# A residual input placed in PSUM by ScalarE's copies, in place of two identity matmuls on TensorE, in an adapter and mixture-of-experts kernel

## The chip, the cores and the metric

One Trainium2 chip, all 8 of its cores. Each core runs the same program on its own eighth of the batch, and the cores exchange nothing. The metric is device time in microseconds of the slowest core, so a core that is not the slowest can lose time at no cost until it becomes the slowest.

## What is computed

Two residual blocks follow each other. x is (64, 32, 128): 64 batch rows of 32 tokens with 128 channels. The first block gives each batch row the adapter of its language (10 languages, inner width 32), adds x to what the adapter gives, normalises over the channels, scales by gamma, shifts by beta, and is added to x again. The second is a mixture of 8 experts and a shared expert of width 512. Cut to what matters:

```python
def _L0_cond_ref(hidden_states, language_ids, W1, b1, W2, b2, gamma, beta):
    w1 = W1[language_ids]
    w2 = W2[language_ids]
    h = jnp.einsum('bsh,bha->bsa', hidden_states, w1) + b1[language_ids][:, None, :]
    h = jax.nn.relu(h)
    adapted = jnp.einsum('bsa,bah->bsh', h, w2) + b2[language_ids][:, None, :]
    x = hidden_states + adapted
    mean = jnp.mean(x, axis=-1, keepdims=True)
    var = jnp.mean(jnp.square(x - mean), axis=-1, keepdims=True)
    normed = (x - mean) * jax.lax.rsqrt(var + LN_EPS)
    return normed * gamma[language_ids][:, None, :] + beta[language_ids][:, None, :]

def _L1_cond_ref(h, gating_probs, shared_gate_prob, Wg, Wu, Wd, Sg, Su, Sd):
    g = jnp.einsum('bsd,edf->ebsf', h, Wg)
    u = jnp.einsum('bsd,edf->ebsf', h, Wu)
    expert_outs = jnp.einsum('ebsf,efd->ebsd', jax.nn.silu(g) * u, Wd)
    expert_output = jnp.einsum('be,ebsd->bsd', gating_probs, expert_outs)
    shared = jnp.einsum('bsf,fd->bsd', jax.nn.silu(h @ Sg) * (h @ Su), Sd)
    sg = shared_gate_prob[:, :, None]
    return (1.0 - sg) * expert_output + sg * shared

x = x + _L0_cond_ref(x, itok_B_0_8, ...)
x = x + _L1_cond_ref(x, fside_Bx8_0, condB_sharedgateprob[:, None], ...)
```

## The kernel before, in words

A core has 8 batch rows, 256 tokens (N), in TT = 2 blocks of 128. There are two parts: a front, in which the adapter block is worked out once, and a main loop over 9 experts in 18 half groups, which fills the rest of the span. No scheduler sets an order. Each engine has its own list of instructions, written by hand, and counters (semaphores) with `wait_ge` tie the lists together; each engine runs its list strictly in order.

**Loads.** SyncE issues all loads but one on one queue, in the order in which they are needed: `small` (x with channels on the partitions, W1, the gates, b1, the language numbers; L205), `w2` (W2 and b2; L206, called w_in in the profile, which drops numbers from names), then gate and up weights of expert 1, of expert 0, the down weights of expert 0, and so on (L209, L212). The tables of beta and gamma come on ScalarE's queue (L247).

**The front on TensorE.** 16 filler matmuls on a constant run first (L436, `busy(WARM)`). When `small` has landed, the hidden layer of the adapters of all languages is worked out at once, 320 rows in KA = 3 banks `hid_ps` (L443, `hidden`); a second matmul subtracts a huge number from every row that does not belong to a token's language (L447, `push_away`, which needs `chosen` from VectorE), so that the relu leaves those at zero. ScalarE takes the relu of banks 0 and 2 (L254), VectorE that of bank 1 (L331). Then y, tokens on the partitions, is summed in two banks `y_ps`, one for each token block: first x itself, as x times an identity matrix (L459), then three products of the hidden rows with W2 (L469). These are float32 matmuls, each of which the profile shows as two passes.

```python
            pe.wait_ge(s_ident, 1)
            for t in range(TT):
                nc.tensor.matmul(y_ps[t][:, 0:D], x_in[:, t * P:(t + 1) * P], ident[:, :], start=True, stop=False)
            pe.wait_ge(s_w2, 16)
```

The product i waits for its relu: `s_hid` for i = 0 and 2, `s_hid_mid` for i = 1 (L462 to L467).

**After y.** VectorE takes mean and variance (L340 to L345), GpSimd the power -0.5 (L242, `rstd`), VectorE `centered` = (y - mean) times gamma (L349), VectorE and ScalarE the diagonal matrices of rstd (L353, L289), and TensorE multiplies `centered` by them (L490), which turns the result back to channels on the partitions and adds it to x and beta already summed there (L482, L483). While TensorE waits, 8 filler matmuls run (`busy(FILL)`). gamma for each token comes from a matmul (L477), and ScalarE copies it to `gamma_tok` (L284).

**ScalarE's order around this.** warm-up of the table (L249), the two relus (L254), then the first half of the rounding of expert 1's gate weights (L264, `weight_high(1, 0)`, which waits for their load, `s_gu[1]`), then `gamma_tok` (L284), the second half (L264), the diagonal (L289), and x2T (L291, L293). So `gamma_tok`, and through it `centered` and L490, stand behind a load of 512 KB.

Of the kernel before, what the change touches and what calls it, by code (L numbers as in the profile page):

```python
# [12 lines left out]
P = 128  # L13
# [5 lines left out]

def adapter_moe(nc, small, w2, tables, gate_up, down, outT):  # L20

# [34 lines left out]
    with ctx:  # L56
# [15 lines left out]
        small_in = sb("small_in", [P, small.shape[1]])  # L72
        x_in, w1_in, gates_in, b1_in, lang_bits, shared_in = (small_in[:, a:z] for a, z in zip(at, at[1:]))
        w2_in = sb("w2_in", [P, KA, D])
        tables_in = sb("tables_in", [P, 2, D])
# [48 lines left out]

        s_small = sem("s_small")
        s_w2 = sem("s_w2")
        s_tables = sem("s_tables")
# [75 lines left out]
        @block.sync  # L203
        def _(sp):
            sp.dma_start(small_in[:, :], small).then_inc(s_small, 16)  # L205
            sp.dma_start(w2_in[:, :, :], w2).then_inc(s_w2, 16)  # L206

            def load_gate_up(e):
                sp.dma_start(gu_raw[:, e, :, :], gate_up[e]).then_inc(s_gu[e], 16)  # L209

            def load_down(e):
                sp.dma_start(dn_raw[:, e, :], down[e]).then_inc(s_dn[e], 16)  # L212

            load_gate_up(1)
            load_gate_up(0)
            load_down(0)
            for e in range(2, EX):
                load_gate_up(e)
                load_down(e - 1)
            load_down(EX - 1)  # L220

            sp.wait_ge(s_result, 1)
            sp.dma_start(outT, result[:, :]).then_inc(s_store, 16)
            sp.wait_ge(s_store, 16)
# [20 lines left out]
        def _(act):  # L245
            act.wait_ge(s_zero_tab, 1)
            act.dma_start(tables_in[0:L, :, :], tables).then_inc(s_tables, 16)  # L247
            act.wait_ge(s_neg_half, 1)
            nc.scalar.activation(warm[:, :], neg_half[:, 0:1], ACT.Silu)  # L249

            act.wait_ge(s_small, 16)
# [179 lines left out]
        def _(pe):  # L431
# [5 lines left out]

            busy(WARM)

            pe.wait_ge(s_small, 16)  # L440
# [15 lines left out]
            push_away(2)  # L456
            pe.wait_ge(s_ident, 1)
            for t in range(TT):
                nc.tensor.matmul(y_ps[t][:, 0:D], x_in[:, t * P:(t + 1) * P], ident[:, :], start=True, stop=False)  # L459
            pe.wait_ge(s_w2, 16)  # L460
            for i in range(KA):
# [6 lines left out]
                for t in range(TT):  # L468
                    mm = nc.tensor.matmul(y_ps[t][:, 0:D], hid[:, i, t * P:(t + 1) * P], w2_in[:, i, :],  # L469
                                          start=False, stop=i == KA - 1)  # L470
                    if i == KA - 1:
                        mm.then_inc(s_y, 1)

            pe.wait_ge(s_tables, 16)
            pe.wait_ge(s_onehot, 1)
# [103 lines left out]

INPUTS = ["small", "w2", "tables", "gate_up", "down"]  # L580

# [39 lines left out]
```

## Time and profile before

| What | Value |
|---|---|
| median of 3 runs | 58.22 us (58.06 to 59.48) |
| the profiled execution's own time | 58.09 us |
| its span, slowest core (core 4) | 56.6 us |
| spans of the 8 cores | 55.5 to 56.6 us |
| TensorE, matmuls busy | 52.2 us, 92% of the span |
| VectorE busy | 40.7 us, 72% |
| ScalarE busy | 32.7 us, 58% |
| GpSimd busy | 2.7 us, 5% |

The time is 1.5 us longer than the span, for what lies before the first and after the last instruction. Engine names in the rows: PE is TensorE's matmuls, PEld its weight loads, DVE VectorE, ACT ScalarE, POOL GpSimd, SPq the queue of SyncE that issues DMAs. Matmuls overlap, so a group's busy time is a little longer than what it adds to the chain.

### The profile page before, as it was taken

How to read it: one execution, taken by the hardware profiler on the slowest of the kernel's cores; microseconds unless marked ns; L12 is line 12 of the kernel's file. 1: busy time of each engine (PE TensorE's matmuls, PEld its weight loads, DVE VectorE, ACT ScalarE, POOL GpSimd, SP SyncE). 2: the span in 40 equal slices, each digit the busy share in tenths (PEclk: the TensorE clock that was granted, in tenths of full speed). 3: DMA queues.
4: the chain of work that ended last, by engine and by line, in shares of the span. 5: the costliest groups of instructions: out<-in, count | busy, mean ns of one | idle time of the engine just before them, and what ended most of it. 6: DMA issues, size and time to landing. Idle time of an engine off the chain costs nothing.

```text
span 56.6 us, 1261 instructions; the slowest of 8 cores (55.5 to 56.6 us)
## 1 busy us (share of the span) xinstructions
PE 52.2 (92%) x367; PEld 47.7 (84%) x367; DVE 40.7 (72%) x87; ACT 32.7 (58%) x64; POOL 2.7 (5%) x12
## 2 busy tenths in 40 slices
PE   2998999999999999999999999999999999999900
PEld 2664799967899999999999999999999999997700
DVE  0204464679548998899899699899699999299130
ACT  0073081645874695675986855987939957734000
POOL 3720000400000000000000000000000000000000
PEclk9999999999999999999999999999999999999999
DMA  0499799998798999999400000000000000000002
GB/s 0 47 294 293 180 327 307 287 356 264 240 214 323 409 361 327 290 367 316 184 29 12 0 0 0 0 0 0 0 0 0 0 0 12 0 6 0 0 0 93
DMA packets 3050, 7.83 MB, mean 138 GB/s; under 512 B 346, under 2 KB 612, under 8 KB 3044
## 3 DMA queue, kind: packets, MB, share of 16 engines
q1 hardware_dynamic: 3024, 7.74, 45.7%
q8 instruction: 3, 0.05, 0.3%
q14 instruction: 3, 0.02, 0.1%
q10 hardware_dynamic: 20, 0.01, 0.1%
HBM read 7.62 MB, written 0.13 MB: 137 GB/s over the span
## 4 chain that ended last, share of the span: by engine, by line
PE 86%; DMA 7%; issue 1%; DVE 1%; DVEq 0%
PE down_ps L541 14%; PE gate_ps L494 7%; PE gate_ps L495 7%; PE gate_ps L496 7%; DMA small_in<-in_small 7%; PE up_ps L494 6%; PE up_ps L496 6%; PE up_ps L495 6%; PE down_ps L494 4%; PE down_ps L496 4%; PE down_ps L495 4%; PE gate_ps L504 3%; PE gate_ps L443 3%; PE up_ps L515 3%; PE gate_ps L436 2%; PE gate_ps L469 1%
## 5 line engine op out<-in xcount | busy, mean ns | idle before, releaser
L260 ACT ACTIVATE silu<-gate_ps 128x512 f32<-128x512 f32 x18 | 10.8, 598 | 9.0 <-PE gate_ps L496 8.6
L369 DVE TENSOR_TENSOR h<-up_ps,silu 128x512 f32<-128x512 f32 (+1 forms) x18 | 12.1, 673 | 4.5 <-ACT silu L260 2.9
L365 DVE TENSOR_TENSOR gu_lo<-gu_raw,gu_hi 128x512 fp32r<-128x512 f32 x16 | 10.9, 686 | 0.0
L494 PE MATMUL gate_ps<-x2T_hi,gu_hi 128*128 128x256 f32 x32 | 10.7, 334 | 0.0
L264 ACT ACTIVATE gu_hi<-gu_raw 128x512 fp32r<-128x512 f32 x16 | 9.8, 622 | 0.0
L541 PE MATMUL down_ps<-h,dn_raw 128*128 128x256 f32 x36 | 9.2, 379 | 0.0
L495 PE MATMUL gate_ps<-x2T_hi,gu_lo 128*128 128x256 f32 x32 | 9.0, 280 | 0.0
L496 PE MATMUL gate_ps<-x2T_lo,gu_hi 128*128 128x256 f32 x32 | 8.9, 279 | 0.0
L496 PE MATMUL up_ps<-xs_lo,gu_hi 128*128 128x256 f32 x31 | 8.7, 281 | 0.0
L494 PE MATMUL up_ps<-xs_hi,gu_hi 128*128 128x256 f32 x31 | 8.7, 281 | 0.0
L495 PE MATMUL up_ps<-xs_hi,gu_lo 128*128 128x256 f32 x31 | 8.7, 279 | 0.0
L541 PEld LDWEIGHTS down_ps<-h,dn_raw 128*128 128x128 f32 x36 | 6.2, 190 | 0.5
L495 PEld LDWEIGHTS gate_ps<-x2T_hi,gu_lo 128*128 128x128 f32 x32 | 6.1, 190 | 0.2
L494 PEld LDWEIGHTS gate_ps<-x2T_hi,gu_hi 128*128 128x128 f32 x32 | 6.1, 189 | 0.2
L436 PE MATMUL gate_ps<-const-bfloat16-1.0 128*128 128x256 bf16 x28 | 5.2, 354 | 1.1 <-PEq L573 1.1
L388 DVE TENSOR_TENSOR h_lo<-h,h_hi 128x512 fp32r<-128x512 f32 x9 | 6.1, 683 | 0.0
L280 ACT ACTIVATE h_hi<-h 128x512 fp32r<-128x512 f32 x9 | 5.6, 623 | 0.9 <-DVE h L369 0.9
L496 PEld LDWEIGHTS gate_ps<-x2T_lo,gu_hi 128*128 128x128 f32 x32 | 6.1, 189 | 0.0
L496 PEld LDWEIGHTS up_ps<-xs_lo,gu_hi 128*128 128x128 f32 x31 | 5.8, 188 | 0.0
L494 PEld LDWEIGHTS up_ps<-xs_hi,gu_hi 128*128 128x128 f32 x31 | 5.8, 188 | 0.0
L495 PEld LDWEIGHTS up_ps<-xs_hi,gu_lo 128*128 128x128 f32 x31 | 5.8, 188 | 0.0
L494 PE MATMUL down_ps<-h_hi,dn_hi 128*128 128x256 f32 x18 | 5.2, 290 | 0.0
(92 smaller groups left out, 77.5 us busy)
## 6 DMA issues: line engine op xcount, KB each, us to landing
gu_raw<-in_gate_up SPq DMA_DIRECT2D x9, 512.0 KB, 12.7
dn_raw<-in_down SPq DMA_DIRECT2D x9, 256.0 KB, 14.6
small_in<-in_small SPq DMA_DIRECT2D x1, 329.5 KB, 3.7
w_in<-in_w SPq DMA_DIRECT2D x1, 192.0 KB, 4.0
outT<-result SPq DMA_DIRECT2D x1, 128.0 KB, 1.8
tables_in<-in_tables ACTq DMA_DIRECT2D x1, 10.0 KB
```

Source lines behind the costliest of these rows:

```text
L260: nc.scalar.activation(silu[:, g % NP, :], gate_ps[g % NP][:, :], ACT.Silu).then_inc(s_silu, 1)
L264: nc.scalar.activation(gu_hi[:, e - 1, m, :], gu_raw[:, e, m, :], ACT.Copy).then_inc(s_whi, 1)
L280: nc.scalar.activation(h_hi[:, n % NS, :], h[:, g % NH, :], ACT.Copy).then_inc(s_hhi, 1)
L365: nc.vector.tensor_tensor(gu_lo[:, e - 1, m, :], gu_raw[:, e, m, :], gu_hi[:, e - 1, m, :].bitcast(F32), ALU.subtract).then_inc(s_wlo, 1)
L369: nc.vector.tensor_tensor(h[:, g % NH, cols], up_bank(g, k)[:, cols], silu[:, g % NP, cols], ALU.mult).then_inc(s_h, 1)
L388: nc.vector.tensor_tensor(h_lo[:, n % NS, :], h[:, g % NH, :], h_hi[:, n % NS, :].bitcast(F32), ALU.subtract).then_inc(s_hlo, 1)
L436: nc.tensor.matmul(fill_ps[:, 0:N], filler[:, 0:P], filler, start=True, stop=True)
L443: nc.tensor.matmul(hid_ps[i][:, 0:N], small_in[:, N + i * P:N + (i + 1) * P], x_in, start=True, stop=False)
L494: nc.tensor.matmul(ps, a_hi, b_hi, start=first, stop=False)
L495: nc.tensor.matmul(ps, a_lo, b_hi, start=False, stop=False)
L496: return nc.tensor.matmul(ps, a_hi, b_lo, start=False, stop=last)
L541: mm = nc.tensor.matmul(down_ps[:, 0:N], dn_raw[:, e, d], h[:, g % NH, k * N:(k + 1) * N], start=g == 0 and k == 0, stop=g == G - 1 and k ...
```

## The change

x comes to the core a second time, as `xtok`, with tokens on the partitions (128 KB), by a DMA put between `small` and `w2` on SyncE's queue. After the 16 filler matmuls TensorE runs one short filler matmul into each of the two y banks, which leaves them in the state in which later matmuls add to what is there. ScalarE then copies the two blocks of x over them, before the relus. The two identity matmuls go; in their place TensorE waits for ScalarE's two copies (`s_base`), then adds the three products as before. The wait for the identity matrix moves behind y, to the next matmul that uses it.

```diff
-def adapter_moe(nc, small, w2, tables, gate_up, down, outT):
+def adapter_moe(nc, small, xtok, w2, tables, gate_up, down, outT):
...
+        xtok_in = sb("xtok_in", [P, TT, D])
...
+        s_xtok = sem("s_xtok")
+        s_warm = sem("s_warm")
+        s_base = sem("s_base")
...
             sp.dma_start(small_in[:, :], small).then_inc(s_small, 16)
+            sp.dma_start(xtok_in[:, :, :], xtok).then_inc(s_xtok, 16)
             sp.dma_start(w2_in[:, :, :], w2).then_inc(s_w2, 16)
...
             nc.scalar.activation(warm[:, :], neg_half[:, 0:1], ACT.Silu)
+
+            act.wait_ge(s_xtok, 16)
+            for t in range(TT):
+                act.wait_ge(s_warm, t + 1)
+                nc.scalar.activation(y_ps[t][:, 0:D], xtok_in[:, t, :], ACT.Copy).then_inc(s_base, 1)
 
             act.wait_ge(s_small, 16)
...
             busy(WARM)
+            for t in range(TT):
+                nc.tensor.matmul(y_ps[t][:, 0:D], filler[:, 0:P], filler[:, 0:D], start=True, stop=False).then_inc(s_warm, 1)
 
             pe.wait_ge(s_small, 16)
...
             push_away(2)
-            pe.wait_ge(s_ident, 1)
-            for t in range(TT):
-                nc.tensor.matmul(y_ps[t][:, 0:D], x_in[:, t * P:(t + 1) * P], ident[:, :], start=True, stop=False)
+            pe.wait_ge(s_base, TT)
             pe.wait_ge(s_w2, 16)
...
+            pe.wait_ge(s_ident, 1)
             pe.wait_ge(s_tables, 16)
...
+        arrays["xtok"] = a["x"][own].reshape(per * S // P, P, D).transpose(1, 0, 2)
```

TensorE's list in the front, before. up_ps1 and gate_ps2 are the two y banks, gate_ps0, gate_ps1 and up_ps0 the three banks of the hidden layer:

```order
L436 MATMUL gate_ps0<-const-bfloat16-1.0 128x256 x16
L443 MATMUL gate_ps0<-small_in 128x256 [waits s_small]
L443 MATMUL gate_ps1<-small_in 128x256
L447 MATMUL gate_ps0<-chosen,away 128x256 [waits s_away,s_chosen]
L447 MATMUL gate_ps1<-chosen,away 128x256
L443 MATMUL up_ps0<-small_in 128x256
L447 MATMUL up_ps0<-chosen,away 128x256
L459 MATMUL up_ps1<-ident,small_in 128x128 [waits s_ident]
L459 MATMUL gate_ps2<-ident,small_in 128x128
L469 MATMUL up_ps1<-w2_in,hid 128x128 [waits s_w2,s_hid]
L469 MATMUL gate_ps2<-w2_in,hid 128x128
L469 MATMUL up_ps1<-w2_in,hid 128x128 [waits s_hid_mid]
```

The same place with the change:

```order
L447 MATMUL gate_ps0<-const-bfloat16-1.0 128x256 x16
L451 MATMUL up_ps1<-const-bfloat16-1.0 128x128
L451 MATMUL gate_ps2<-const-bfloat16-1.0 128x128
L456 MATMUL gate_ps0<-small_in 128x256 [waits s_small]
L456 MATMUL gate_ps1<-small_in 128x256
L460 MATMUL gate_ps0<-chosen,away 128x256 [waits s_away,s_chosen]
L460 MATMUL gate_ps1<-chosen,away 128x256
L456 MATMUL up_ps0<-small_in 128x256
L460 MATMUL up_ps0<-chosen,away 128x256
L480 MATMUL up_ps1<-w2_in,hid 128x128 [waits s_base,s_w2,s_hid]
L480 MATMUL gate_ps2<-w2_in,hid 128x128
L480 MATMUL up_ps1<-w2_in,hid 128x128 [waits s_hid_mid]
```

Two matmuls have gone from between the hidden layer and the products, and two others stand behind the fillers, ahead of the wait for `small`; the first product now follows the last `push_away` directly.

ScalarE's list in the same stretch, before:

```order
L249 ACTIVATE warm<-neg_half 128x1 [waits s_neg_half]
L254 ACTIVATE hid<-gate_ps0,small_in 128x256 [waits s_small,s_hid_ps]
L254 ACTIVATE hid<-up_ps0,small_in 64x256 [waits s_hid_ps]
L264 ACTIVATE gu_hi<-gu_raw 128x512 [waits s_gu1]
L284 ACTIVATE gamma_tok<-up_ps2 128x256 [waits s_gamma_ps]
```

and with the change:

```order
L255 ACTIVATE warm<-neg_half 128x1 [waits s_neg_half]
L260 ACTIVATE up_ps1<-xtok_in 128x128 [waits s_xtok,s_warm]
L260 ACTIVATE gate_ps2<-xtok_in 128x128 [waits s_warm]
L265 ACTIVATE hid<-gate_ps0,small_in 128x256 [waits s_small,s_hid_ps]
L265 ACTIVATE hid<-up_ps0,small_in 64x256 [waits s_hid_ps]
L275 ACTIVATE gu_hi<-gu_raw 128x512 [waits s_gu1]
L295 ACTIVATE gamma_tok<-up_ps2 128x256 [waits s_gamma_ps]
```

The two copies stand ahead of the relus and behind a wait for the new load.

## Rows read from the trace of the kernel before

**Rows 1.** The page's chain that ended last: shares by engine, then by line
```profile
PE 86%; DMA 7%; issue 1%; DVE 1%; DVEq 0%
PE down_ps L541 14%; PE gate_ps L494 7%; PE gate_ps L495 7%; PE gate_ps L496 7%; DMA small_in<-in_small 7%; PE up_ps L494 6%; PE up_ps L496 6%; PE up_ps L495 6%; PE down_ps L494 4%; PE down_ps L496 4%; PE down_ps L495 4%; PE gate_ps L504 3%; PE gate_ps L443 3%; PE up_ps L515 3%; PE gate_ps L436 2%; PE gate_ps L469 1%
```

**Rows 2.** The chain in order of time, core 4: start, length, what
```profile
1.06 3.70 DMA small_in<-in_small
...
7.54 0.22 PE up_ps L459 x2
7.77 0.22 PE gate_ps L459 x2
```

**Rows 3.** Timeline of core 4, front: start, length, instruction, idle before and releaser
```profile
1.10 3.57 PE L436 MATMUL gate_ps<-const-bfloat16-1.0 128*128 128x256 bf16 x16 [1.10 <-PEq L573]
...
4.51 0.20 ACT L249 ACTIVATE warm<-neg_half 128x1 f32<-128x1 f32 x1
...
4.89 1.89 PE L443 MATMUL gate_ps<-small_in 128*128 128x256 f32 x4 [0.23 <-DMA small_in<-in_small]
...
6.99 0.47 ACT L254 ACTIVATE hid<-gate_ps,small_in 128x256 f32<-128x256 f32 x1 [2.28 <-PE gate_ps L447]
...
7.11 0.48 DVE L331 TENSOR_SCALAR hid<-gate_ps,small_in 128x256 f32<-128x256 f32 x1 [0.86 <-PE gate_ps L447]
...
7.38 0.39 PE L459 MATMUL up_ps<-ident,small_in 128*128 128x128 f32 x2
...
7.83 0.39 PE L469 MATMUL up_ps<-w_in,hid 128*128 128x128 f32 x2
```

**Rows 4.** Timeline of core 4, from the statistics of y to x2T
```profile
9.21 0.30 DVE L340 BATCH_NORM_STATS2 stats<-up_ps 128x6 f32<-128x128 f32 x1 [1.17 <-PE up_ps L469]
...
11.25 0.40 ACT L289 ACTIVATE diag<-ident,rstd 128x128 f32<-128x128 f32 x1 [0.47 <-POOL rstd L242]
11.26 0.28 DVE L353 TENSOR_SCALAR diag<-ident,rstd 128x128 f32<-128x128 f32 x1 [0.28 <-POOL rstd L242]
...
11.66 0.30 PEld L490 LDWEIGHTS down_ps<-diag,centered 128*128 128x128 f32 x2 [0.38 <-issue]
11.69 0.46 PE L490 MATMUL down_ps<-diag,centered 128*128 128x128 f32 x2
...
12.25 0.28 ACT L291 ACTIVATE x2T<-down_ps 128x128 f32<-128x128 f32 x1 [0.60 <-PE down_ps L490]
```

**Rows 5.** DMA issues of the page: KB each, us from issue to landing
```profile
small_in<-in_small SPq DMA_DIRECT2D x1, 329.5 KB, 3.7
w_in<-in_w SPq DMA_DIRECT2D x1, 192.0 KB, 4.0
```

**Rows 6.** Timeline of core 4: the issue of the load of w2
```profile
1.49 0.42 SPq L206 DMA_DIRECT2D w_in<-in_w  x1
```

**Rows 7.** Stretches of core 4: us, busy by engine, granted clock, DMA share, GB/s
```profile
7.00:8.00 1.00, 1.00 (x10) 0.86 (x9) 0.86 (x4) 0.82 (x2) 0.00 (x0) 1.00 1.08 340
```

**Rows 8.** Timeline of core 1, the same part of the front
```profile
8.37 0.30 DVE L340 BATCH_NORM_STATS2 stats<-up_ps 128x6 f32<-128x128 f32 x1 [1.17 <-PE up_ps L469]
...
9.29 0.63 ACT L264 ACTIVATE gu_hi<-gu_raw 128x512 fp32r<-128x512 f32 x1 [2.02 <-DMA gu_raw<-in_gate_up]
...
10.31 0.35 DVE L349 SCALAR_TENSOR_TENSOR centered<-up_ps,moments,gamma_tok 128x128 f32<-128x128 f32 x1 [0.85 <-ACT gamma_tok L284]
...
11.26 0.46 PE L490 MATMUL down_ps<-diag,centered 128*128 128x128 f32 x2 [0.54 <-DVE diag L353]
```

**Rows 9.** Spans and mean granted clock of two of the cores
```profile
core 1: 56.1 us, clock 1.000
...
core 4: 56.6 us, clock 1.000
```

**Rows 10.** Timeline of core 7: the first hidden-layer matmuls
```profile
4.73 1.18 PE L443 MATMUL gate_ps<-small_in 128*128 128x256 f32 x4
```

More of the change, by code:

```diff
@@ L577, in build_program @@
     return nc
-INPUTS = ["small", "w2", "tables", "gate_up", "down"]
+INPUTS = ["small", "xtok", "w2", "tables", "gate_up", "down"]
 def kernel(**inputs):
```

## The prediction

> **What bounds the kernel now.** I read the chain of work that ended last first. TensorE has 86% of it, the load of `small` 7%, nearly nothing else is on it [rows 1]. So a microsecond is won where TensorE's list gets shorter or where it waits less, and the main loop behind the front runs at TensorE's pace whatever happens in the front: the front's end is passed on to the end of the span one for one. The chain in order of time puts the change's target on the chain: `small` lands at 1.06 + 3.70 = 4.76 us, and the four passes of the identity matmuls, L459, take 0.22 + 0.22 = 0.44 us of it [rows 2]. Next I read the timeline of the slowest core around them: the reader is to see what else is ready when L459 starts, at 7.38 [rows 3]. Then the same stretch on the other cores, since the time is that of the slowest of eight: core 1 has an earlier y and yet no early end, as one wait of ScalarE on a load holds it [rows 8, 9]. Last the DMA issues, as the change puts one more on the queue [rows 5 to 7].
>
> **What goes: L459.** From its first pass at 7.38 to the first product's at 7.83 are 0.45 us [rows 3]. Not all of it is won. The first product waits for the relu of bank 0, which ends at 6.99 + 0.47 = 7.46 [rows 3], later than the 7.38 at which TensorE would now be free. The price of such a release is in the trace at L490: VectorE's diagonal ends at 11.26 + 0.28 = 11.54, the weight load starts at 11.66, the matmul at 11.69, so 0.15 later; and the pair of passes takes 0.46 us there where a pair that follows another takes 0.39, so 0.07 more for a weight load that nothing covers [rows 3, 4]. The first product then starts at 7.46 + 0.15 = 7.61 in place of 7.83, 0.22 earlier, and gives 0.07 back: **0.15 us** are left. The bounds are 0.45 (the relu is never late) and 0.15. The relu of bank 1 ends at 7.11 + 0.48 = 7.59 [rows 3], and the second product comes 0.45 after the first, at some 8.1: no new wait there. What is late next is thus the first relu, and behind it ScalarE, not x.
>
> **What is added on TensorE.** Two matmuls of 128 columns behind the fillers. 16 of 256 columns take 3.57 us, 0.22 each [rows 3], so these cost 0.11 each, 0.22 together. On core 4 the fillers end at 4.67 and the next matmul starts at 4.89, after 0.23 idle for `small` [rows 3]: covered, cost nothing. On a core where `small` lands earlier they cost up to 0.22, but such a core is ahead by more than that. The Trainium skill speaks against seeding a bank from ScalarE (PSUM — Partial Sum Buffer, summary: a seed written by an engine other than TensorE must be zero, and other seeds belong through TensorE, as the identity matmul does), since a matmul adds only where an earlier matmul has written. The two fillers are the answer to that rule: by it they cannot be left out, so their 0.22 belongs to the change; no run here shows what a bank without them does.
>
> **What is added on ScalarE.** Two copies of 128x128 from SBUF into PSUM. No row has that form. From PSUM to SBUF 128x128 takes 0.28 (L291), from SBUF with a scale per row 0.40 (L289) [rows 4]; I take 0.3 each, 0.6 for the two, with 0.8 as the upper and 0.5 as the lower end. ScalarE is free from 4.51 + 0.20 = 4.71 and has nothing until the relu at 6.99, 2.28 idle [rows 3]. They have to wait for `xtok`. w2 was issued at 1.49 and landed 4.0 later, at 5.49, so 192 KB took 0.73 us behind `small` [rows 2, 5, 6]; 128 KB at that pace take 0.49, and `xtok` lands at 5.25. The copies end at 5.85, 1.1 us ahead of the relu queued behind them: cost nothing. That cover is gone if `xtok` lands after 6.4. TensorE's new wait, `s_base`, is met at 5.9, long before 7.4. w2 lands at about 6.0, still ahead of its first use at 7.6.
>
> **What is moved: every load behind `xtok`.** All of them come later by the time of 128 KB. The lower bound is 0.39, at the 340 GB/s of the stretch from 7 to 8 us [rows 7]; the queue's own pace behind `small` gives 0.49; the upper bound is a quarter of what the 512 KB of expert 1 took on core 1, from about 5.49 to 9.29, 0.95 [rows 5, 6, 8]. Below nothing is excluded, as the loads share the queue. I take 0.49, the row nearest in place. Who waits for them is the core of this forecast. On core 1 ScalarE stands 2.02 us before L264 until expert 1's weights are there, at 9.29; `gamma_tok` is queued behind it, `centered` waits 0.85 for that, and L490 starts at 11.26 [rows 8]. Without this wait it would start 11.69 - 9.21 = 2.48 after the statistics, as on core 4 [rows 4], at 8.37 + 2.48 = 10.85. So on core 1 the load, not y, sets the front's end, and it moves by the full 0.49: L490 at 11.75, span 56.1 + 0.49 = 56.6 [rows 9]. Moving the wait for the identity matrix costs nothing, as L459 passed it at 7.38 already.
>
> **The sum.** Core 4 gains 0.15: 56.6 goes to 56.45. Core 1 loses 0.49: 56.1 goes to 56.6, and is now the slowest (with 0.39, 56.5). The slowest core's span goes from 56.6 to between 56.5 and 56.6. Against the profiled execution's own time, 58.09, that is 58.0 to 58.1; the median of the three runs, 58.22, lies 0.13 above it, so for a median I expect **58.15 us**: no change that can be measured. A measurement of this kernel tells about 2% (1.2 us) from no change; all the terms here are smaller.
>
> **Rivals.** First, **full credit**: the first relu is ready in time on the slowest core, and no core is held by expert 1's load: 58.09 - 0.45 = 57.65. For it: a core with late matmuls in the hidden layer has more room between relu 0 and the products. Against it: 7.46 against 7.38 on core 4, and the 2.02 on core 1 [rows 3, 8]. Chance 0.12.
>
> Second, **slower: the load of expert 1 comes later than its share**. Its place is L264 on the core where the load is last; it decides as soon as L264 there starts after about 9.8 (where core 1 ends with core 4's old span). With the upper price, 0.95, core 1 has 56.1 + 0.95 = 57.05, 0.45 over the old slowest: 58.55. For it: the same load that made core 1 wait 2.02 us shows how uneven landings are. Against it: the queue's pace of 0.39 to 0.49. To reach 2% it would have to come 1.65 us later on core 1. Chance 0.17.
>
> Third, **`xtok` itself is late** and holds the first relu. It decides from a landing at 6.4, 1.15 later than I work out, and each 0.1 beyond costs 0.1; a landing at 6.8 puts core 4 at 56.45 + 0.4 and gives about 58.3. Against it are 1.1 us of room. Chance 0.04.
>
> Fourth, **TensorE's clock**. On core 4 the four passes of L443 take 1.89 us, on core 7 1.18 for the same work [rows 3, 10]: on core 4 they run first at the lower of the two levels, 1.2 GHz, then at 2.4, after fillers from 1.10 to 4.67 and 0.23 idle. If the two matmuls that fill this idle time brought the higher level sooner, core 4 would win up to 1.89 - 1.18 = 0.71, and core 1's load would still hold the slowest at some 57.9. Against it: core 1 and core 4 do the same fillers, and the level rises at different times. The Trainium skill (TensorE: Matmul & The Clock Gate, "What's actually happening") says that the clock is low by default, that activity releases it, and that the moment is not tied to the kernel's start; by that rule the moment is luck on each core in each run and the filling changes little, and the two rows agree. Chance 0.04.
>
> That x reaches the sum without L459 is sure from the order of the lists; a change that does nothing is no case here.
>
> **How the numbers follow.** The forecast has 0.63, and its own range, from the bounds 0.39 to 0.6 of the load and 0.15 to 0.3 of y, is 57.9 to 58.4 with the spread of a median. Full credit and the clock take the range to 57.6 at the lower end, and the late load to 58.8 at the upper. Faster by over 2% needs 57.05 or less, beyond all cases but both gains with no load waited for: 0.02. Slower by over 2% is the far tail of the second rival: 0.04. Within 2%: 0.94.
>
> **What would show it.** In the changed trace: L459's place empty and a gap of 0.1 to 0.3 us on TensorE before the first product (L480), ended by the first relu; two copies (L260) of about 0.3 us between 5.2 and 6.0; ScalarE's wait before the rounding of expert 1's weights (L275) longer by 0.4 to 0.5 on most cores, and on the slowest one `centered` waiting for `gamma_tok`. I am wrong if the spans fall by 0.4 on all cores (no load was waited for), if the copies come after 6.4, or if the first product starts as soon as `push_away` is done.

## The result and the profile after the change

| | before | after |
|---|---|---|
| median of 20 runs each | 58.16 us | 58.55 us |
| ratio, 95% interval | | 1.0082 [1.006, 1.0104] |
| spans of the 8 cores | 55.5 to 56.6 us | 56.3 to 57.0 us |

The changed kernel is 0.8% slower: 0.39 us, well under 2%, and clear of noise, as the interval does not reach 1. The forecast was 58.15; 58.55 is the time that stood beside the second rival, the late load of expert 1. In most runs of the experiments further down TensorE's granted clock was lower, mostly 0.86 over the span, for the kernel before as well, so that times of 61 to 64 us stand there, and only times of one job are compared. The first thing to see after the change is a new entry in the page's chain that ended last:

```profile
PE 74%; DMA 13%; issue 2%; SPq 2%; DVE 2%; ACT 1%; DVEq 0%; ACTq 0%
PE down_ps L553 14%; DMA gu_raw<-in_gate_up 13%; PE gate_ps L506 7%; PE gate_ps L507 7%; PE gate_ps L508 7%; PE up_ps L508 6%; PE up_ps L506 6%; PE up_ps L507 6%; PE down_ps L506 5%; PE down_ps L508 4%; PE down_ps L507 4%; PE gate_ps L516 3%; PE up_ps L527 3%; PE down_ps L502 1%; PE gate_ps L447 1%
```

Before, the chain began with the load of `small`, 7%, and then the front's matmuls [rows 1]. Now it begins with a load of weights (gu_raw, 13%), and the front's matmuls are gone from it. The chain in order of time, core 0 (start, length, what; pieces under 0.2 us are left out), shows how it reaches the main loop:

```profile
1.06 0.39 SPq L210
1.50 0.42 SPq L211
1.98 0.42 SPq L212
2.44 7.35 DMA gu_raw<-in_gate_up
10.09 0.32 issue
10.41 0.38 ACT gamma_tok L295
11.16 0.34 DVE centered L360
11.50 0.21 DVE diag L364
```

SyncE issues `small`, xtok, w2 and then expert 1's weights, at 2.44; they land at 9.79, and ScalarE, VectorE and TensorE follow in single file. Before, the same issue stood half a microsecond earlier (core 0, before):

```profile
1.49 0.42 SPq L206 DMA_DIRECT2D w_in<-in_w  x1
1.96 0.90 SPq L209 DMA_DIRECT2D gu_raw<-in_gate_up  x2
```

The timeline of core 0 after the change, the lines that answer to [rows 3, 4]:

```profile
4.87 0.28 ACT L260 ACTIVATE up_ps<-xtok_in 128x128 f32<-128x128 f32 x1
5.09 0.26 ACT L260 ACTIVATE gate_ps<-xtok_in 128x128 f32<-128x128 f32 x1
...
6.78 0.47 ACT L265 ACTIVATE hid<-gate_ps,small_in 128x256 f32<-128x256 f32 x1 [1.43 <-PE gate_ps L460]
...
7.55 0.46 PE L480 MATMUL up_ps<-w_in,hid 128*128 128x128 f32 x2 [0.22 <-DMA w_in<-in_w]
...
9.01 0.30 DVE L351 BATCH_NORM_STATS2 stats<-up_ps 128x6 f32<-128x128 f32 x1 [1.18 <-PE up_ps L480]
...
9.88 0.63 ACT L275 ACTIVATE gu_hi<-gu_raw 128x512 fp32r<-128x512 f32 x1 [1.98 <-DMA gu_raw<-in_gate_up]
```

The copies do what they were to do, 0.28 and 0.26 us. But y's first product waits for w2 (0.22), and ScalarE waits 1.98 for expert 1's weights, with `gamma_tok` queued behind. Two other cores:

```profile
6.45 0.47 ACT L265 ACTIVATE hid<-gate_ps,small_in 128x256 f32<-128x256 f32 x1 [0.63 <-PE gate_ps L460]
7.03 0.30 PEld L480 LDWEIGHTS up_ps<-w_in,hid 128*128 128x128 f32 x2 [0.42 <-issue]
7.06 0.46 PE L480 MATMUL up_ps<-w_in,hid 128*128 128x128 f32 x2
...
8.53 0.30 DVE L351 BATCH_NORM_STATS2 stats<-up_ps 128x6 f32<-128x128 f32 x1 [1.02 <-PE up_ps L480]
...
9.70 0.63 ACT L275 ACTIVATE gu_hi<-gu_raw 128x512 fp32r<-128x512 f32 x1 [2.13 <-DMA gu_raw<-in_gate_up]
...
10.72 0.35 DVE L360 SCALAR_TENSOR_TENSOR centered<-up_ps,moments,gamma_tok 128x128 f32<-128x128 f32 x1 [1.11 <-ACT gamma_tok L295]
...
11.66 0.46 PE L502 MATMUL down_ps<-diag,centered 128*128 128x128 f32 x2 [0.79 <-DVE diag L364]
```

That is core 1. Its w2 was in time, and y went as worked out: the first product 0.14 after the relu's end (6.92), 0.46 for the pair, and from the first relu to the statistics 8.53 - 6.45 = 2.08 us, where core 4 took 9.21 - 6.99 = 2.22 before [rows 3, 4]. The 0.14 won there is lost again in the wait for the load. Core 6, the first product:

```profile
7.53 0.46 PE L480 MATMUL up_ps<-w_in,hid 128*128 128x128 f32 x2 [0.53 <-DMA w_in<-in_w]
```

A way to tell who holds a core: a core that is held by y alone starts L502 2.48 after its statistics [rows 4]. Worked out from the timelines of all cores after the change (us):

| core | 0 | 1 | 2 | 3 | 4 | 5 | 6 | 7 |
|---|---|---|---|---|---|---|---|---|
| statistics of y | 9.01 | 8.53 | 7.96 | 8.10 | 8.86 | 8.46 | 8.98 | 9.09 |
| first L502 | 11.84 | 11.66 | 11.33 | 11.27 | 11.79 | 11.37 | 11.46 | 11.57 |
| difference | 2.83 | 3.13 | 3.37 | 3.17 | 2.93 | 2.91 | 2.48 | 2.48 |

Six cores of eight are held by expert 1's load. Before, it was core 1 alone (11.26 - 8.37 = 2.89 [rows 8]). On a core that is held, L502 starts 2.04 to 2.06 behind the load's landing.

**A second loss, in the main loop.** From the first L490 to the last matmul every core took 41.75 to 41.79 us before; from the first L502 it is 41.86 to 41.88 on every core now, though the change edits nothing there. The place is one silu, 10.4 us behind L490 or L502. Timelines of core 0, ScalarE, before and then after:

```profile
21.13 0.60 ACT L260 ACTIVATE silu<-gate_ps 128x512 f32<-128x512 f32 x1 [0.65 <-PE gate_ps L496]
```

```profile
22.52 0.60 ACT L271 ACTIVATE silu<-gate_ps 128x512 f32<-128x512 f32 x1 [0.96 <-PE gate_ps L508]
```

Behind the front's end the silu is at 21.13 - 10.77 = 10.36 before and at 22.52 - 11.84 = 10.68 now, with 0.31 more idle time. The view names a matmul as releaser, but that is only the last event it knows of: in the records of ScalarE's list the 59th entry, a wait, is met, and 0.35 us pass before the 60th, a wait that is met too. VectorE's list is full there, so all of it comes 0.3 late, and TensorE in the end waits for h_lo, the low part of an expert's inner values that VectorE works out (24.98 - 10.77 = 14.21 behind L490 before, 26.37 - 11.84 = 14.53 behind L502 now). After, core 0:

```profile
26.37 0.68 DVE L399 TENSOR_TENSOR h_lo<-h,h_hi 128x512 fp32r<-128x512 f32 x1
```

```profile
27.03 0.28 PE L508 MATMUL up_ps<-xs_lo,gu_hi 128*128 128x256 f32 x1
27.16 0.19 PEld L506 LDWEIGHTS down_ps<-h_hi,dn_hi 128*128 128x128 f32 x1
27.19 0.36 PE L506 MATMUL down_ps<-h_hi,dn_hi 128*128 128x256 f32 x1
27.27 0.19 PEld L507 LDWEIGHTS down_ps<-h_hi,dn_lo 128*128 128x128 f32 x1
27.38 0.28 PE L507 MATMUL down_ps<-h_hi,dn_lo 128*128 128x256 f32 x1
```

h_lo ends at 27.05; the steps from matmul to matmul are 0.16 and 0.19 here, where 0.12 is the rule: 0.11 us lost once, too short for any list of waits. From the slowest core before (4) to the slowest after (0) the span grew by 0.43 us: 0.15 up to L502 (11.69, 11.84), 0.12 in the main loop, and 0.16 behind the last matmul (3.11, 3.27), where the output is stored. The last is not shown to come with the change: in `after_gamma_first` below, with the same load and copies, it is 2.99 to 3.02 on the four cores at full clock. One execution does not carry such a sum either: in `before_gamma_first` below, with no load added, the last core's L490 starts at 12.01. The 20 runs of each kernel carry the 0.39.

### The profile page after: what moved, and what is told of

Its sections match the earlier page's. It is cut to its first block, busy times and chain, and to the rows that moved or that the text cites. A ratio compares the mean times of both kernels' runs of the same rounds, so it can differ in the third digit from the quotient of the medians.

```text
span 57.0 us, 1264 instructions; the slowest of 8 cores (56.3 to 57.0 us)
## 1 busy us (share of the span) xinstructions
PE 52.2 (92%) x365; PEld 47.6 (84%) x365; DVE 40.6 (71%) x87; ACT 33.0 (58%) x66; POOL 2.7 (5%) x12
## 2 busy tenths in 40 slices
DMA packets 3194, 7.96 MB, mean 140 GB/s; under 512 B 362, under 2 KB 756, under 8 KB 3188
## 4 chain that ended last, share of the span: by engine, by line
PE 74%; DMA 13%; issue 2%; SPq 2%; DVE 2%; ACT 1%; DVEq 0%; ACTq 0%
PE down_ps L553 14%; DMA gu_raw<-in_gate_up 13%; PE gate_ps L506 7%; PE gate_ps L507 7%; PE gate_ps L508 7%; PE up_ps L508 6%; PE up_ps L506 6%; PE up_ps L507 6%; PE down_ps L506 5%; PE down_ps L508 4%; PE down_ps L507 4%; PE gate_ps L516 3%; PE up_ps L527 3%; PE down_ps L502 1%; PE gate_ps L447 1%
```

## The experiments

Theory 1: the new load alone is the loss, through expert 1's weights and w2, and comes from where it stands in SyncE's queue. Theory 2: the copies and the new waits cost time themselves.

**The load alone, the change without its load.** `load_only` is the kernel before with one DMA more, which nobody waits for:

```diff
             sp.dma_start(small_in[:, :], small).then_inc(s_small, 16)
+            sp.dma_start(xtok_in[:, :, :], xtok).then_inc(s_xtok, 16)
             sp.dma_start(w2_in[:, :, :], w2).then_inc(s_w2, 16)
```

> The kernel before with the extra load of x alone (128 KB behind small, nothing reads it), so TensorE and ScalarE do what they did before. Theory 1, the load: expert 1's weights reach ScalarE's rounding about 0.9 us later on most cores, as in the changed kernel, gamma_tok waits behind them, and the time rises by at least what the change cost, 0.4 to 0.7 us, to some 58.6 to 58.9 (ratio 1.007 to 1.012), as the gain at y is missing. Theory 2, the new work on TensorE and ScalarE (two short matmuls, two copies, the new waits) costs the time: no change, 58.1 to 58.2.

`no_load` is the changed kernel without the DMA; ScalarE copies x from `small`, block by block with the channels on the partitions, so what is added to y is each block transposed:

```diff
-            sp.dma_start(xtok_in[:, :, :], xtok).then_inc(s_xtok, 16)
...
-            act.wait_ge(s_xtok, 16)
+            act.wait_ge(s_small, 16)
...
-                nc.scalar.activation(y_ps[t][:, 0:D], xtok_in[:, t, :], ACT.Copy).then_inc(s_base, 1)
+                nc.scalar.activation(y_ps[t][:, 0:D], x_in[:, t * P:(t + 1) * P], ACT.Copy).then_inc(s_base, 1)
```

> The changed kernel without the extra load: ScalarE copies x from small, where it has channels on the partitions, so y is summed over x transposed block by block; all the rest as in the change. Theory 1: expert 1's weights are back at 7.9 to 9.2 us, and what is left is the gain at y, 0.15 to 0.3 us on the slowest core: 57.9 to 58.1 (ratio 0.994 to 0.999). Theory 2: the loss stays, 58.5 (ratio 1.007).

Measured: `load_only` 63.44 us against 62.9, ratio 1.0079 [1.0049, 1.011], the whole loss. `no_load` 62.87, ratio 0.999 [0.9954, 1.0026]. Theory 1 holds for the loss. What theory 2 costs is hidden in `no_load` behind the gain at y (from relu to statistics 2.08 on all 8 cores), and is at most 0.5% by this interval; its one part that shows is the main loop's 0.11 us. In `load_only` both ways of paying are seen on core 2:

```profile
7.88 0.46 PE L472 MATMUL up_ps<-w_in,hid 128*128 128x128 f32 x2 [0.51 <-DMA w_in<-in_w]
...
10.03 0.63 ACT L267 ACTIVATE gu_hi<-gu_raw 128x512 fp32r<-128x512 f32 x1 [2.54 <-DMA gu_raw<-in_gate_up]
```

The core with the latest end of the front there, core 6, pays by w2 alone (first product, then the statistics at 9.61 and the front's last step 2.48 behind them, at 12.09):

```profile
8.15 0.46 PE L472 MATMUL up_ps<-w_in,hid 128*128 128x128 f32 x2 [0.66 <-DMA w_in<-in_w]
```

**gamma ahead of the load.** ScalarE makes `gamma_tok` first and rounds expert 1's weights behind it, so that y's path no longer stands behind the load:

```diff
-            weight_high(1, 0)
             act.wait_ge(s_gamma_ps, 1)
...
                                  ACT.Copy).then_inc(s_gamma, 1)
-            weight_high(1, 1)
+            weight_high(1, 0)
...
                                  ACT.Copy, scale=rstd[:, 1:2]).then_inc(s_diag_act, 1)
+            weight_high(1, 1)
```

In the changed kernel:

> The changed kernel with gamma_tok's copy ahead of the rounding of expert 1's weights on ScalarE, and the second half of that rounding behind the diagonal. Theory 1: the load is as late as in the change, but gamma_tok no longer stands behind it, L490 follows the statistics of y by about 2.5 us on every core, and the time falls to 57.7 to 58.0 (ratio 0.992 to 0.998). Theory 2: 58.5 still. Theory 3, the late loads are paid in the main loop and not at gamma_tok: 58.4 to 58.6.

In the kernel before:

> The kernel before with the same new order on ScalarE and nothing else. Theory 1: only the cores whose weights are late gain (0.41 us on core 1 of the trace), and core 4, which did not wait, not; the slowest core gains 0 to 0.2: 57.9 to 58.2 (ratio 0.996 to 1.000). Theories 2 and 3: 58.2.

Measured in the same job: the changed kernel so edited 63.03, ratio 1.0007 [0.9951, 1.0062]; the kernel before so edited 62.68, ratio 0.9955 [0.9891, 1.0019]. L502 now starts 2.48 after the statistics on all 8 cores of the changed kernel, and no loss is left that the interval, which still allows 0.6%, would show. The other way of paying stays; its core 0:

```profile
8.03 0.46 PE L480 MATMUL up_ps<-w_in,hid 128*128 128x128 f32 x2 [0.99 <-DMA w_in<-in_w]
```

So expert 1's load through `gamma_tok` is one way in which the new load costs: in the changed kernel's trace it holds the three cores with the latest L502 (0, 4 and 1). w2 is the other: it holds the latest core of `load_only` and of `after_gamma_first`, and with gamma first in both kernels 63.03 against 62.68 is still 0.35 us, without an interval. How the 0.8% divides between the two is not shown. Whether the edit makes the kernel before faster was open, and was run twice more:

> The kernel before with gamma_tok's copy first, once more, since the interval of its first comparison (0.989 to 1.002) leaves open whether it beats the kernel before. By theory 1 only cores with late weights gain, and the slowest is mostly one with a late y: 0.995 to 1.000.

> The kernel before with gamma_tok ahead of the rounding of expert 1's weights, once more: 0.2 to 0.6% under before, as the two runs of it so far (0.9955 with an interval from 0.9891 to 1.0019, and 61.61 against 61.9 us) leave it open. Nothing won: within 0.2%.

61.61 against 61.9, and 62.99 against 62.69, without an interval in either: nothing is shown to be won. The third of these ran beside the change without its load, with gamma first:

> The change without its load (ScalarE copies x with the channels on the partitions, block by block, so the output is another one), and gamma_tok ahead of the rounding of expert 1's weights: the most that the change could give if its load cost nothing and no core waited for expert 1. By my steps 0.15 us of y, in a span where y alone sets the front's end: 0.2 to 0.6% under before (full credit for the identity matmuls 0.8%). If the identity matmuls' place is worth nothing there, it is that of gamma_tok ahead alone in this job, within 0.2%.

62.78 against 62.69; where the clock was full on all cores, 58.28 and 58.35, and `before_gamma_first_3` 58.28. My 0.2 to 0.6% was a miss: with no load at all and nobody waiting for expert 1, the change gives nothing that these few runs show, as 0.14 is won at y and 0.11 lost in the main loop.

**What in the load costs: its bytes or its slot.** An eighth of the rows (16 KB) in the same place:

```diff
-            sp.dma_start(xtok_in[:, :, :], xtok).then_inc(s_xtok, 16)
+            sp.dma_start(xtok_in[0:16, :, :], xtok[0:16, :, :]).then_inc(s_xtok, 16)
```

> The kernel before with an extra load in the same place that nothing reads, of 16 rows of 1 KB, 16 KB in place of 128. If the delay comes with one more DMA in the queue, whatever its size, expert 1's weights land about 0.9 us later than before, at a median of 9.2 to 9.4 us over the cores, and w2 at 5.5 to 7.5, as in the changed kernel; the ratio is 1.005 to 1.010. If it comes with the bytes, they land within 0.2 us of before (8.3 to 8.6, w2 about 5.1) and the ratio is 1.000 to 1.002.

All the bytes, but inside w2's DMA (x packed behind w2 in one array), with the original order of ScalarE and with gamma first:

```diff
-            sp.dma_start(xtok_in[:, :, :], xtok).then_inc(s_xtok, 16)
-            sp.dma_start(w2_in[:, :, :], w2).then_inc(s_w2, 16)
+            sp.dma_start(w2x_in[:, :, :], w2x).then_inc(s_w2, 16)
...
-            act.wait_ge(s_xtok, 16)
+            act.wait_ge(s_w2, 16)
```

> The changed kernel with x in the same DMA as w2 (one load of 320 KB, rows of 2.5 KB), so that the queue holds as many DMAs as before and as many bytes as the change. If the delay comes with one more DMA: expert 1's weights land near 8.3 to 8.7, x and w2 at 5.5 to 6.0, and the time is 0.15 to 0.3 us under that of before (ratio 0.995 to 0.998). If it comes with the bytes in this stretch of the queue: they land at 9.0 to 9.5 and the ratio is 1.004 to 1.010. A new risk in both: ScalarE's copies now wait for w2's landing, and where it is after 6.5 they hold the first relu.

> The same with gamma_tok's copy ahead of the rounding of expert 1's weights. If the load acts through gamma_tok alone, the ratio is under 1 whichever way the load is delayed: 0.992 to 0.998. If w2's late landing is the other half of the cost, y itself is late on some cores and the ratio is 0.998 to 1.006.

Two loads of 16 KB behind each other:

> The kernel before with two extra loads of 16 KB between small and w2, read by nothing. Theory A: each takes one more issue slot of 0.47 us, expert 1's weights are issued at 2.9 us and land at a median of 9.5 to 9.8 (8.33 before, 9.00 with one such load), w2 at 6.5 to 7.5. Theory B': only the first extra DMA costs, since the third DMA in the queue meets a stretch in which the loads stall: they stay at 9.0 to 9.2.

No new load, but SyncE held back ahead of expert 1's:

```diff
+            sp.wait_ge(s_away, 1)
             load_gate_up(1)
```

> The kernel before, no new load, but SyncE waits for GpSimd's table of what is kept (done at about 2.46 us) ahead of issuing expert 1's weights, so that they are issued at about 2.5 in place of 1.96 us. If the price of the change's load lies in the slot of issue (all that is behind it starts later), expert 1's weights land 0.5 to 0.9 later than before, at 8.8 to 9.2 (median over the cores), and the time is 0.3 to 0.8% over before. If it lies in one more transfer among those under way, they land at 8.3 to 8.6 and the time is that of before.

The table has when the last of a load's 16 pieces was in, from the landing records, as a median over the 8 cores (us), and when SyncE issued expert 1's weights. `before_gamma_first` and its repeats, `no_load` and `no_load_gamma_first` have the loads of the kernel before and stand for it in their jobs.

| kernel | expert 1 issued | w2 landed | expert 1 landed | the same in its job without the edit |
|---|---|---|---|---|
| before | 1.96 | 5.03 | 8.33 | |
| after | 2.44 | 6.47 | 9.31 | |
| load_only | 2.43 | 6.40 | 9.23 | 8.34, 8.53 |
| tiny_load | 2.42 | 6.57 | 9.00 | 8.46 |
| merged | 1.96 | 5.86 | 8.49 | 8.46 |
| two_tiny | 2.89 | 7.56 | 9.39 | |
| delayed_issue | 2.55 | 5.36 | 9.39 | 8.60, 8.46 |

Executions with the loads of the kernel before differ by 0.27 among themselves (8.33 to 8.60), so that a tenth says nothing here. An eighth of the bytes has most of the price (0.54 of 0.70 to 0.89), all the bytes inside w2's DMA next to none (0.03, and 8.49 again in `merged_gamma_first`), and a 0.59 later issue without any transfer as much as the load itself (0.79 to 0.93). `delayed_issue`, core 0:

```profile
2.55 0.80 SPq L209 DMA_DIRECT2D gu_raw<-in_gate_up  x2
...
9.50 0.63 ACT L265 ACTIVATE gu_hi<-gu_raw 128x512 fp32r<-128x512 f32 x1 [2.09 <-DMA gu_raw<-in_gate_up]
```

So the slot, that is the later issue, is enough by itself to make expert 1's weights about as late as the change made them. In `tiny_load` and `delayed_issue` the landing is later by 1.2 to 1.6 times the delay of the issue; `two_tiny` was to show 9.5 to 9.8 by this and stays under it, at 9.39 for 0.93 of delay. The Trainium skill says (DMA: Bandwidth & Descriptors, "Issuing engines are not separate DMA queues") that the time to initiate a DMA is usually small beside the DMA itself; here it counted, as 0.59 us of SyncE alone made the weights 0.79 to 0.93 later, and the same bytes without a slot 0.03 later. Why the delay grows on the way is open, and so is w2's: 0.48 later issued in `after`, it lands 1.4 later. That the slot is not the only thing that makes expert 1's weights late is seen under "Another queue" below.

In time: `delayed_issue` 63.15 against 62.69, `tiny_load` 61.62 and `merged` 62.39 against 61.9, `merged_gamma_first` 62.13, `two_tiny` 63.7 against 63.09, all without an interval; `tiny_load` shows no loss at all, where 0.5 to 1% was expected. `merged` was, with the weights back at 8.49, expected to win back the loss and did not: the copies and y now wait for one landing, and that is as late as its last piece. Its core 6:

```profile
7.75 0.28 ACT L259 ACTIVATE up_ps<-w2x_in 128x128 f32<-128x128 f32 x1 [3.03 <-DMA w2x_in<-in_w2x]
...
8.76 0.46 PE L479 MATMUL up_ps<-w2x_in,hid 128*128 128x128 f32 x2 [2.46 <-ACT hid L264]
```

**Another queue.** If the slot of SyncE is the price, ScalarE can issue the load. Behind its tables:

```diff
             act.dma_start(tables_in[0:L, :, :], tables).then_inc(s_tables, 16)
+            act.dma_start(xtok_in[:, :, :], xtok).then_inc(s_xtok, 16)
```

> The changed kernel with x's extra load issued by ScalarE, behind the load of the tables, so that SyncE issues expert 1's weights at 1.96 us as before and not at 2.44; the bytes are those of the change. Theory A, two thirds of the delay come from the issue slot that the extra DMA takes on SyncE: expert 1's weights land at a median of 8.4 to 8.8 us (8.33 before, 9.31 in the change), w2 at 5.0 to 5.6, and the time is 0.0 to 0.3 us under that of before (ratio 0.995 to 1.000). Theory B, the delay comes from the load itself, on whichever queue: they land at 9.0 to 9.5, ratio 1.004 to 1.010.

> The same with gamma_tok's copy ahead of the rounding of expert 1's weights: the gain at y without the wait on the load. If the load acted through gamma_tok and through w2 alone, this is the fastest version of the change: 0.2 to 0.4 us under before (ratio 0.993 to 0.997). If something else in the change costs, not under the same order put into the kernel before (0.9955 and 61.61 against 61.9 us in two comparisons).

As ScalarE's first instruction, ahead of its wait and the tables:

```diff
+            act.dma_start(xtok_in[:, :, :], xtok).then_inc(s_xtok, 16)
             act.wait_ge(s_zero_tab, 1)
             act.dma_start(tables_in[0:L, :, :], tables).then_inc(s_tables, 16)
```

> The changed kernel, the new load issued by ScalarE as its first instruction (about 1.1 us), beside small on SyncE's queue, so that SyncE issues w2 and expert 1's weights where the kernel before does. Issue slot: expert 1's weights land at 8.3 to 8.7, and the time is within 0.3% of before or up to 0.5% under it. One more transfer: they land at 9.0 to 9.4 as in the changed kernel, and the time is 0.5 to 1% over before. For either, small may land later by up to 0.5 us, as it shares with 128 KB, and then the whole front is later by that.

And the kernel before with gamma first and w2 moved to ScalarE's queue, which takes a slot away from SyncE:

> The kernel before, without the change, with gamma_tok's copy first and w2 issued by ScalarE behind the tables, so that SyncE issues expert 1's weights one slot earlier, at 1.5 us. Theory A: they land 0.3 to 0.5 us earlier, at 7.8 to 8.1; w2 lands at 5.3 to 6.3, still before its use. The time is that of gamma_tok first alone, 0 to 0.3 us under before (ratio 0.995 to 1.000), since no engine waits for these weights any longer.

Measured, the fastest run of each: 63.72 and 64.11 for the first two and 63.15 for the last, against 59.39 for the kernel before in their job; `act_first` 60.0 to 60.28 where the clock was full on all cores, against 58.28 of `before_gamma_first_3` in its job. All are misses. `act_queue` on core 1, the view of one tile:

```profile
L253 ACTq DMA_DIRECT2D xtok_in<-in_xtok x1: 371/371/371, 2.0 to 2.0; - x1
...
DMA to landing us min/median/max: 7.6/7.6/7.6
```

Issued at 2.0, x lands 7.6 later, together with expert 1's weights, and everything on ScalarE stands behind it. TensorE waits for the relu behind the copies, and runs at the lower level of its clock when it starts again, 0.50 granted (the column before the last two; core 1, the first product and a stretch behind it):

```profile
10.83 0.77 PE L480 MATMUL up_ps<-w_in,hid 128*128 128x128 f32 x2 [3.30 <-ACT hid L265]
12.00:14.00 2.00, 2.00 (x12) 2.00 (x11) 0.46 (x2) 0.00 (x0) 0.00 (x0) 0.50 0.89 291
```

L502 starts at 15.4 to 17.4 on the 8 cores, 4 to 6 us later than in the changed kernel. Expert 1's weights were issued at 1.95, as before, and landed at 9.17 in the median all the same: where the slot was to give 8.4 to 8.8, this is the 9.0 to 9.5 that stood for the load itself on whichever queue. In `before_w2_act_gamma_first` they were issued a slot earlier, at 1.49, with w2 gone from ahead of them, and landed at 7.48, earlier than the 7.8 to 8.1 expected; but w2, issued by ScalarE at 2.07, landed at 10.47, and y waited for it, on core 0:

```profile
10.59 0.46 PE L469 MATMUL up_ps<-w_in,hid 128*128 128x128 f32 x2 [2.72 <-DMA w_in<-in_w]
```

In `act_first` three cores came out as hoped: `small` in at 4.63 to 4.76, x by 4.94 and expert 1's weights at 8.19 to 8.53, as before. On the others `small`, issued in the same moment, landed at 5.33 to 6.49, on core 4 the latest, and expert 1's weights at 8.98 to 10.46 (9.29 in the median of all 8, issued at 1.98):

```profile
6.62 2.05 PE L456 MATMUL gate_ps<-small_in 128*128 128x256 f32 x4 [1.73 <-DMA small_in<-in_small]
```

The same section of the Trainium skill says that loads of all issuing engines run on the same DMA engines and interleave; these traces agree: the second queue saves the slot (issue at 1.95), and then x and expert 1's weights come in together, both late (9.68 and 9.25 on core 1 of `act_queue`). So expert 1's weights are late by 0.6 to 0.8 with one more transfer and no later issue (`act_queue`), and by 0.8 to 0.9 with a later issue and no more transfer (`delayed_issue`). The change has both; how they share its 0.98 is not shown.

**The main loop's 0.11 us.** It is in `after`, `no_load`, `after_gamma_first` and `no_load_gamma_first`, on each core at full clock, and not in `act_first` and `act_queue`, where ScalarE's list has one instruction more. One more wait that is long met, in the changed kernel, and five in the kernel before (whose list is then as long as the changed one's):

```diff
             act.wait_ge(s_neg_half, 1)
+            act.wait_ge(s_neg_half, 1)
             nc.scalar.activation(warm[:, :], neg_half[:, 0:1], ACT.Silu)
```

> The changed kernel with one more wait on ScalarE's list in the front, on a semaphore that has long been met. In the changed kernel ScalarE stands idle 0.35 us between the 59th and the 60th entry of its list, on all cores, where both neighbours are waits that are met; silu, VectorE behind it and one down matmul come late, and TensorE loses 0.11 us there (first L502 to the last matmul: 41.87, before 41.76). If the idle time belongs to the place in the list, the 60th entry is now another one, behind a wait that is late anyway: no idle time, 41.76 again, and 0.1 us less than the changed kernel. If it belongs to the two copies or to the new load, it stays at 41.87.

> The kernel before with five more waits on ScalarE's list in the front, all long met, so that its list is as long up to the main loop as the changed kernel's. Place in the list: idle time of 0.35 us ahead of the same silu as in the changed kernel, 41.87 from the first L490 to the last matmul, and 0.1 us (0.2%) over before, with no copy and no load added. Copies or load: 41.76, time as before.

The silu of the same place, in `before_five_waits` on core 0 and in `after_one_wait` on core 4:

```profile
22.52 0.60 ACT L265 ACTIVATE silu<-gate_ps 128x512 f32<-128x512 f32 x1 [0.99 <-PE gate_ps L501]
```

```profile
21.99 0.60 ACT L272 ACTIVATE silu<-gate_ps 128x512 f32<-128x512 f32 x1 [0.65 <-PE gate_ps L509]
```

From the front's end to the last matmul: 41.87 to 41.91 on the 8 cores of `before_five_waits`, 41.75 and 41.76 on the two cores of `after_one_wait` at full clock. The idle time goes with the place in the list, both ways. In total time neither shows (62.86 against 63.21, and 63.57, ratio 1.013 [0.9992, 1.0268]).

## Why the prediction was wrong

- **What bounds the kernel, and L459's 0.15 us: right.** The first relu is late next, its product starts 0.14 behind it, and the exposed pair takes 0.46. From relu to statistics 2.08 in place of 2.22 us, 0.14 won where w2 was in time, and on all 8 cores of `no_load`.
- **The priming matmuls: right in their cost.** On core 0, where `small` was in at 4.28, L456 starts at 4.68, right behind them: the 0.22 that was put down for a core with an early `small`. That such a core is ahead by more was not so on core 7: `small` is in at 4.00, the earliest, and the relu starts at 7.02, the latest, as its four passes of L456 take 2.02.
- **The copies: right.** 0.28 and 0.26 us in place of 0.3, done at 5.35 on core 0, 1.4 ahead of the relu.
- **"w2 lands at about 6.0, still ahead of its first use": wrong.** 6.47 in the median, up to 7.31, and cores 0 and 6 waited 0.22 and 0.53 for it. In `load_only` and `after_gamma_first` it sets the latest core.
- **"All of them come later by the time of 128 KB ... I take 0.49": this is the step that failed.** Expert 1's weights came 0.98 later in the median, twice the 0.49 and beyond the 0.95 that I had as the upper bound. That bound mixes two cores: on core 1 itself w2 landed at 4.79 and the weights at 9.21, and a quarter of that is 1.10. I priced the bytes, by the queue's pace, and neither the slot of issue nor one more transfer; the bytes alone are next to nothing (`merged`), a later issue alone is enough for nearly all (`delayed_issue`), and so is the transfer on another queue (`act_queue`). The row with the issue of w2 at 1.49, 0.42 long [rows 6], had the slot's length in it, and I used it only for a pace.
- **"Who waits for them is the core of this forecast. On core 1 ...": wrong by the same step.** On core 1 the forecast nearly held, the weights came 0.41 later and L502 starts at 11.66, where 11.75 was worked out; on the others they came up to 1.72 later, and six cores of eight are held. The trace of before allowed the sum, with the 2.05 from the landing to L490 on core 1 (9.21, 11.26): the load could come 1.63 later at no cost on core 4 (8.01, 11.69), but only 0.64 on core 0 (8.08, 10.77) and 0.25 on core 5 (9.09, 11.39), which the 0.49 would have held too. I looked only for the core that already waited, and which core that is changes with the execution: in `no_load`, with the loads of before, it is cores 2 and 3 (3.36 and 3.10 from the statistics to the product with the diagonal, in place of 2.48).
- **The second rival** names the right mechanism and the wrong extent. Its time came out, 58.55, but by core 1 alone at 0.95; in fact it is a smaller excess on most cores, 0.1 us of the main loop on top, and 0.14 of y won on some. That the number agrees is luck.
- **The fourth rival**, the clock, is not seen: the four passes of L456 take 1.08 to 2.02 by core, those of L443 took 1.18 to 2.05. Its 57.9 does not follow either, as by the prediction's own price core 1 holds the slowest at 58.0 to 58.1.
- **Not in the prediction at all: ScalarE's idle 0.35 us in the main loop**, 0.11 us of TensorE's time. Every added instruction was priced by its duration, and not by the place to which it moves what is behind it in the list.

The parts fit together: `load_only` 0.79% of 58.16 is +0.46 us, `no_load` -0.1% is -0.06 (0.14 won, 0.11 lost again, by the traces), in sum +0.40, measured +0.39. Each of the two parts has an interval of some 0.2 us to either side, so that the agreement to 0.01 is luck, and the split of `no_load` rests on the traces alone.

## What to carry to other kernels

Price a load that is put into a queue of issues by the slot as well as by its bytes, for every load behind it, and look up who waits for each of those on all cores, not only who waits now: here one more load with a slot of 0.47 us made the load two places behind it 0.98 late, where the bytes by their pace gave 0.49. Where an engine makes something needed early behind a wait for a big load, put it ahead of that wait; then the load may come late without holding it, though a smaller load that is needed early, here w2, can still hold the front. And where a kernel is slower by 0.1 us on every core alike, compare the lists from a common mark to the end: a constant shift at one place is found that way, not in the table of waits.

## What was not expected of the hardware

A load issued 0.59 us later lands 0.79 to 0.93 later, with no other transfer added; and with 128 KB on a second queue, issued 0.1 us after it, a load of 512 KB is late by as much (9.17 in place of 8.33 to 8.60), while the same bytes inside the transfer ahead of it hardly do (8.49 against 8.46). Why is open.

ScalarE stood idle 0.35 to 0.38 us between the 59th and the 60th entry of its list, on all 8 cores, in the 7 kernels here whose list puts two met waits there; in the others a longer wait or instruction stands at that place, and no idle time of its own can be told from it. In the time before that place both kernels' traces have packets of another kind, in the summary of the DMA queues of core 0 after the change, from 20 to 22.5 us:

```profile
q14 instruction: 1, 0.01, 0.8%
```

The Trainium skill (Runtime: NRT & Kernel Launch, "Instruction fetch mechanics") has it that an engine's instructions are fetched in blocks and that the cost of crossing from one to the next is mostly hidden. That this idle time is such a crossing would fit the packets, but no run here shows it; that it is bound to the place in the list is shown.
